# Low half of the shared up weights on VectorE instead of GpSimd, that of the down weights on GpSimd in four pieces

## The diff under test

```diff
--- before.py
+++ after.py
@@ -242,7 +242,7 @@
                 e = sp.value_load(exp_i[0:1, bass.ds(t, 1)], min_val=0, max_val=E - 1)
                 start = sp.value_load(start_i[0:1, bass.ds(t, 1)], min_val=0, max_val=SLOTS // HALF - 1)
                 if not first:
-                    sp.wait_ge(s["v_w1l"], t)
+                    sp.wait_ge(s["v_w1l"], t + 1)
                 sp.dma_start(stage1[:], w1[bass.ds(e, 1), :, :, :].rearrange("e p k n -> (e p) k n")).then_inc(s["d_stage1"], 16)
                 if first:
                     sp.wait_ge(s["d_scat"], 64 * B)
@@ -352,10 +352,12 @@
                     g.indirect_dma_start(out=sorted_rows, out_offset=bass.IndirectOffsetOnAxis(ap=slot_i[:, j:j + 1], axis=0),
                                          in_=row[:, j, :], in_offset=None).then_inc(s["d_scat"], 16)
 
-            def shared_low(kind, stage):
-
-                pool.wait_ge(s[f"a_w{kind}h"], 1)
-                g.tensor_tensor(odd_w[kind + "l"][:], stage[:], odd_w[kind + "h"][:, :, :].bitcast(F32), ALU.subtract).then_inc(s["p_wl"], 1)
+            def shared_down_low():
+
+                pool.wait_ge(s["a_w2h"], 1)
+                for c in range(0, HC, 2):
+                    g.tensor_tensor(odd_w["2l"][:, c:c + 2, :], stage2[:, c:c + 2, :],
+                                    odd_w["2h"][:, c:c + 2, :].bitcast(F32), ALU.subtract).then_inc(s["p_wl"], 1)
 
             def attention(b, first):
                 if not first:
@@ -370,16 +372,14 @@
                     values_of(0)
                 subtract_max(b, 2)
                 subtract_max(b, 3)
-                if first:
-                    shared_low("1", stage1)
-                else:
+                if not first:
                     scatter(b - 1)
 
             pool.wait_ge(s["v_kT"], 2)
             pool.wait_ge(s["p_dmask"], 4)
             attention(0, True)
             keys_build(1, False)
-            shared_low("2", stage2)
+            shared_down_low()
             with pool.Fori(1, B - 1) as b:
                 attention(b, False)
                 keys_build(b + 1, False)
@@ -766,6 +766,8 @@
                 if not first:
                     hidden_split(f, 3)
                 masked_max(b, 3, first)
+                if first:
+                    split_low("1", odd_w, 1)
                 if not first:
                     hidden_split(f, 4)
                     hidden_split(f, 5)
@@ -784,7 +786,7 @@
                     dve.wait_ge(s["a_wqo"], 2)
                     v.tensor_tensor(wql[:], wq[:], wqh[:, :, :].bitcast(F32), ALU.subtract).then_inc(s["v_wqo"], 1)
                     v.tensor_tensor(wol[:], wo[:], woh[:, :, :].bitcast(F32), ALU.subtract).then_inc(s["v_wqo"], 1)
-                    dve.wait_ge(s["p_wl"], 1)
+                    dve.wait_ge(s["v_w1l"], 1)
                     queries_low(1)
 
                     for e in range(E):
@@ -1212,7 +1214,8 @@
             transposed_queries(0, True)
             pe.wait_ge(s["d_wq"], 16)
             attention(0, True, False)
-            pe.wait_ge(s["p_wl"], 2)
+            pe.wait_ge(s["p_wl"], 4)
+            pe.wait_ge(s["v_w1l"], 1)
             pe.wait_ge(s["v_crow"], 2)
             pe.wait_ge(s["v_wqo"], 2)
             with pe.Fori(1, B - 1) as b:
@@ -1233,7 +1236,7 @@
 
             def routed(t, at, last):
                 f = t + B
-                pe.wait_ge(s["v_w1l"], t + 1)
+                pe.wait_ge(s["v_w1l"], t + 2)
                 for c in range(HC):
                     up(f, c, at, True, HALF if last else S)
                 if not last:
```

## The program it belongs to

```python
def reference(x, ctx, mask, WQ, bQ, ..., sw1, sb1, sw2, sb2):
    x = x + attention(layernorm(x), ctx, ctx, mask, WQ, bQ, WK, bK, WV, bV, WO, bO)
    xf = layernorm(x).reshape(-1, 256)
    top1 = argmax(softmax(xf @ gate_w.T))
    masked = xf[None] * one_hot(top1).T[:, :, None]
    h = relu(einsum('end,edh->enh', masked, w1) + b1[:, None])
    routed = (einsum('enh,ehd->end', h, w2) + b2[:, None]).sum(0)
    shared = relu(xf @ sw1 + sb1) @ sw2 + sb2
    return x + (routed + shared).reshape(x.shape)
```

## Where the time went without the edit

| what | value |
|---|---|
| time, median of 3 runs | 647.97 us (645.12 to 648.34) |
| the profiled execution | 648.92 us, span 647.1 us |
| TensorE busy | 605.2 us, 94% of the span |
| VectorE busy | 485.2 us, 75% |
| ScalarE busy | 316.8 us, 49% |
| GpSimd busy | 293.1 us, 45% |
| granted TensorE clock, mean | 0.978 of full speed |

### One profiled run, no edit

The page is one execution under the profiler, slowest core; times in us unless marked ns, Lnnn a source line. Parts: engine busy times, 40 slices in busy tenths (PEclk is TensorE's granted clock), DMA queues, the critical chain, the costliest instruction groups (busy, mean ns, idle before and its releaser), DMA issues.

```text
span 647.1 us, 12180 instructions
## 1 busy us (share of the span) xinstructions
PE 605.2 (94%) x4204; PEld 537.5 (83%) x4204; DVE 485.2 (75%) x963; ACT 316.8 (49%) x477; POOL 293.1 (45%) x224
## 2 busy tenths in 40 slices
PE   5994799999999999999999999989999999999992
PEld 3784588888888888888888889688898899899892
DVE  4988898998898898898898885654657557457561
ACT  1361283273372372472472470639458557656650
POOL 3556136146136236236236231404665656657563
PEclk9996799999999999999999999989999999999997
DMA  8499300000000000000000000246552551552401
GB/s 288 173 259 196 118 2 34 34 0 33 32 0 33 32 0 33 32 0 33 32 0 33 32 2 34 93 144 229 204 184 92 215 203 52 212 211 91 185 21 37
DMA packets 25781, 58.85 MB, mean 91 GB/s; under 512 B 4704, under 2 KB 16992, under 8 KB 22944
## 3 DMA queue, kind: packets, MB, share of 16 engines
q1 hardware_dynamic: 19568, 44.77, 20.9%
q0 software_dynamic: 4896, 12.87, 5.6%
q10 hardware_dynamic: 1296, 0.93, 0.6%
HBM read 40.27 MB, written 17.60 MB: 89 GB/s over the span
## 4 chain that ended last, share of the span: by engine, by line
PE 48%; issue 20%; POOL 11%; DVE 9%; DMA 8%; ACT 1%; POOLq 1%; SPq 0%; DVEq 0%
PE ps L1080 14%; PE ps L1100 7%; PE ps L1018 6%; PE ps L990 4%; PE ps L1003 4%; PE ps L1040 4%; POOL out_dram L418 4%; DVE xh L628 3%; PE ps L970 3%; POOL shared_region L405 3%; POOL Zn L405 3%; DMA out_dram<-shared_region,ids_even 2%; DMA X<-in_x_dram 2%; PE ps L1058 2%; PE ps L951 1%
## 5 line engine op out<-in xcount | busy, mean ns | idle before, releaser
L734 DVE TENSOR_TENSOR hl<-hf,hh 128x512 fp32r<-128x512 f32 (+1 forms) x136 | 119.9, 890 | 77.5 <-ACT hh L491 77.5
L341 POOL TENSOR_TENSOR SC<-SC,mx 128x1024 f32<-128x1024 f32 x32 | 68.5, 2140 | 177.2 <-DVE mx L660 177.2
L490 ACT ACTIVATE hf<-ps,b_cur 128x512 f32<-128x512 f32 (+1 forms) x136 | 92.3, 679 | 102.7 <-PE ps L1080 89.8
L1100 PE MATMUL ps<-odd_w2h,hh 128*128 128x256 f32 x384 | 110.3, 287 | 0.0
L1100 PE MATMUL ps<-odd_w2l,hh 128*128 128x256 f32 x384 | 108.0, 281 | 0.0
L1100 PE MATMUL ps<-odd_w2h,hl 128*128 128x256 f32 x384 | 108.0, 281 | 0.0
L491 ACT ACTIVATE hh<-ps,b_cur 128x512 fp32r<-128x512 f32 (+1 forms) x136 | 91.9, 676 | 0.0
L1100 PEld LDWEIGHTS ps<-odd_w2h,hh 128*128 128x128 f32 x384 | 72.8, 190 | 1.2 <-ACT hh L491 0.2
L1100 PEld LDWEIGHTS ps<-odd_w2l,hh 128*128 128x128 f32 x384 | 72.7, 189 | 0.3
L1100 PEld LDWEIGHTS ps<-odd_w2h,hl 128*128 128x128 f32 x384 | 72.7, 189 | 0.0
L1080 PE MATMUL ps<-x2h,odd_w1h 128*128 128x512 f32 x192 | 65.4, 422 | 0.8 <-ACT x2h L480 0.8
(11 more groups left out here) (180 smaller groups left out, 1354.1 us busy)
## 6 DMA issues: line engine op xcount, KB each, us to landing
stage<-in_L_ffn_w_dram SPq DMA_DIRECT2D x18, 1024.0 KB, 5.8
sorted_rows<-fill SPq DMA_DIRECT2D x1, 4626.0 KB, 27.4
shared_region<-sorted_rows SPq DMA_DIRECT2D x9, 514.0 KB, 6.1
X<-in_x_dram SPq DMA_DIRECT2D x8, 512.0 KB, 4.2
resid<-X SPq DMA_DIRECT2D x8, 512.0 KB, 2.6
X<-in_L_ffn_w_dram SPq DMA_DIRECT2D x1, 2048.0 KB, 16.4
stage<-in_L_ffn_sw_dram SPq DMA_DIRECT2D x2, 1024.0 KB, 6.1
crow_cur<-crow SPq DMA_DIRECT2D x9, 128.0 KB, 2.0
```

Of the source, the lines that this page charges most:

```text
L341: g.tensor_tensor(sc, sc, mx[:, i % 2, :].unsqueeze(2).broadcast_to([P, H, KEYS]), ALU.subtract).then_inc(s["p_sub"], 1)
L490: a.activation(hf[:, c % 2, 0:n], up_out, ACT.Relu, bias=b1_cur[:, c:c + 1]).then_inc(s["a_hf"], 1)
L734: v.tensor_tensor(hl[:, c, 0:n], hf[:, c % 2, 0:n], hh[:, c, 0:n].bitcast(F32), ALU.subtract).then_inc(s["v_hl"], 1)
L1100: last = T.matmul(banks[d % len(banks)][:, 0:C], hid[:, c, P * d:P * d + P], at[kind][:, c, :], start=(n == 0), stop=(n == 3 * HC - 1))
```

## Measured

The edit saved 1.4% of the run time.

The kernel after the change takes 638.4 us (median of 4 runs, 636.74 to 640.82) against 648.15 us before: ratio 0.986, 95% interval 0.982 to 0.9899. The profiled execution took 636.74 us, its span is 635.0 us.

A forecast was written before the change was run, and what follows sets the result against it. It took the first batch as bound by VectorE's chain to xh, for which TensorE idles 8.7 us. Transposes of xh starting 6.5 us earlier, with some loss behind them, gave 642.0 us, range 640.0 to 646.5.

The forecast's parts named there:

- which engine goes first: First batch: VectorE starts the moved subtraction at about 40.7 us, before GpSimd's last subtract_max at 40.81; GpSimd waits until about 43.0.
- the 0.68 us of a quarter: Duration of a quarter of such a subtraction on VectorE, from which the moved subtraction was forecast at about 2.3 us.
- the start of the transposes: TensorE, first batch: the transposes of xh start near 50.4 us in place of 56.92, 6.5 us less.
- the whole hold of GpSimd, 2.2 us: GpSimd's last subtract_max ends near 44.9 instead of 42.7, so batch 0's last values end near 50.4 instead of 48.2.
- what follows should move along, with some loss: Work behind the transposes of xh, bound by TensorE and VectorE in turn, starts earlier by the same gain, less some loss.
- some loss, small: Work after the transposes of xh loses some time to GpSimd's four pieces and the residual addition; no size given.
- The rival: GpSimd takes the port first, VectorE's subtraction ends near 45.0, xh ends slightly later; about 649 us, no separate chance given.
- the forecast's rule: First batch: GpSimd, while it runs, holds up VectorE operations whose operands all lie in SBUF; 128x4 addition 3.69 us, xh 5.78.

## Review

### Why the prediction was right in kind and too small

**The main cause.** GpSimd's subtraction of 128x2048 elements for the up weights held up VectorE. Before, the first addition (128x4) of the inverse root with which batch 1 is normalised took 3.69 us while it ran. That put the scaling of the tokens, whose result is xh, under GpSimd's second subtraction, where its four pieces took 5.78 us; TensorE idled 8.7 us for xh. With the up weights' subtraction on VectorE these take 0.17 and 1.37 us, and TensorE does not wait. A kernel with that move alone, the down weights still in one piece, took 636.61 us against 648.73 us before; with the four pieces alone it took 644.19 us. So the move makes the gain, and the cut adds nothing to it. In the traces 7.28 us of the 9.58 us gained are the earlier start of TensorE's work on xh, and most of the rest is TensorE's clock, which no longer falls there.

**Right: which engine goes first.** The forecast was that VectorE would begin its 2.3 us a moment before GpSimd's last maximum subtraction, and that GpSimd would wait. The trace has VectorE's start at 39.88 us, 2.28 us long, GpSimd's at 40.04 us and 3.88 us long in place of 1.90; in the kernel with the move alone the starts are 39.86 and 40.02 us. The Trainium skill, "SBUF — State Buffer", section "SBUF: two separate sides", says that of a VectorE operation with two SBUF inputs and a GpSimd operation that reads SBUF whichever starts first holds the shared ports for its whole instruction; by these two rows the trace agrees. The 2.3 us was said to come from the 0.68 us of a quarter, but four of those make 2.72; the kernel before has the same VectorE operation for the routed tiles at 2.28 to 2.29 us.

**Mis-sized: the start of the transposes.** It was forecast 6.5 us earlier, and came 7.28 us earlier, counted from the last maximum subtraction in both traces. I let the whole hold of GpSimd, 2.2 us, go through to the last values of batch 0. They came 1.44 us later: the hold was 1.98 us, and the other 0.54 us went into slack, since before the change the transposes of the probabilities stood behind other TensorE work for about that long (the exponential ended at 43.80 us, they began at 44.42).

**The step that failed: "what follows should move along, with some loss".** I priced TensorE's wait by its length alone. Behind the 8.7 us without work its granted clock was 0.52 of full speed, near the lower of its two levels (1.2 and 2.4 GHz), and the work that followed (two groups of transposes, and products of relu(b1) with the down weights of an expert) took 5.35 us; after the change the clock is 1.00 there and they take 2.90 us, 2.45 less. The batch behind them gave 0.67 us more; in its first 10 us the granted clock was 0.72 before, 0.83 after. Together these are 3.12 us that the forecast put at nothing. The trace of the kernel before showed it already: the eight transposes of xh took 1.97 us behind the wait and 1.06 us in the next batch. That the clock did this, and not the earlier start, is shown by the kernel before with unused products put into the wait: xh as late as before, the clock 1.00, the same work 2.90 us, the next batch 0.70 us shorter, and 644.24 us in all against 648.73 us. Of these 4.49 us its trace shows 2.89 as won there; the rest stays open. The Trainium skill, "TensorE: Matmul & The Clock Gate", section "What's actually happening", says that an idle TensorE goes to half rate and that activity releases it; the 0.52 and 1.00 agree.

**Right: some loss, small.** From the output projection to the transposes of batch 0's rows it is 0.82 us longer, 12.09 us against 11.27. Of it 0.58 us is a root addition of batch 0 that took 0.74 us under GpSimd's residual addition, and 0.24 us a longer projection. The sum is 7.28 + 2.45 - 0.82 + 0.67 = 9.58 us, against 9.75 us by the medians, whose interval is 6.5 to 11.7 us.

**The rival fell.** It was that GpSimd goes first, that the VectorE subtraction then ends near 45 us, and that xh meets the four pieces. The subtraction ended at 42.16 us, and xh was done 4 us before the first piece.

### What to carry to other kernels

When a small VectorE operation shows microseconds, look for a long GpSimd operation that ends with it, and count what the held chain runs into next: here one hold of 3.7 us pushed it under a second. A wait of TensorE on the critical path that is long enough to take its clock down costs more than its length (here 8.7 us of wait, and 2.45 us behind it), so read the granted clock and the durations just behind it before sizing what is won by removing it. Cutting the GpSimd operation into pieces helped only where something on the chain still met it: alone it took the kernel from 648.73 to 644.19 us, while beside the move the four pieces took 5.00 us in place of 4.58 and gave nothing.

### What the runs showed of the hardware that was not expected

- With the four pieces alone, VectorE's xh and GpSimd's pieces took turns: two of the four pieces of xh took 1.35 us each, each beside one GpSimd piece of 1.30 us. In all xh took 3.57 us in place of 1.37 undisturbed, and GpSimd's four pieces 5.53 us in place of 4.53 in one.
- Not all of VectorE's work is held up. Before the change, a reciprocal and a multiplication that read PSUM (0.26 and 0.42 us) and batch statistics (1.40 us) ran at those times beside GpSimd's maximum subtraction (40.81 to 42.71 us), and the aggregation of the statistics (0.38 us) beside the subtraction of the up weights; with GpSimd idle after the change it took 0.38 us as well. The statistics and their aggregation read and write SBUF alone, so the forecast's rule, that GpSimd holds up VectorE operations whose operands all lie in SBUF, is too wide; it did count the statistics as not held.
- An operation that waits for the other of these two engines shows the wait in its own duration, on either engine (3.69 us in place of 0.17 on VectorE, 3.88 us in place of 1.90 on GpSimd), and not as idle time before it.
